# Keys of the first tile from plain fp32 operands, and key diagonals laid by transfers

## The edit

- Tile 0's keys, and the first half (two of four chunks) of its queries, are computed by plain fp32 matmuls from the unsplit weights in `stage` and from `x_raw`, an fp32 copy that DVE makes of the transposed tile: one matmul for each chunk in place of three.
- The four blocks of `k_diag` are laid by four SP transfers of 64 KB from `kT` in place of four ACT copies.
- The two 1 MB loads, the residual tiles and two bias rows are issued by ACT, at other places in the order.
- Who splits which weight, and the order of work on PE, DVE, ACT and POOL, change with it; on PE the output projection of tile 3 and its attention move ahead.

The diff, cut to its core:

```diff
-        ffn_ps, last_ffn_ps = [b0, b2, b3], [b0, b1]
-
-        x_in_ld, x_res_ld, v_out, v_ld, stored = (
-            sem(n, TILES) for n in ("x_in_ld", "x_res_ld", "v_out", "v_ld", "stored"))
...
-            def row(dst, src, ld):
-                sp.dma_start(dst[:], src.partition_broadcast(P)).then_inc(ld, 16)
...
-            def load_res(t):
-                sp.dma_start(x_res[t][:], res[t]).then_inc(x_res_ld[t], 16)
+            def keys_diagonal(t):
+                sp.wait_ge(kT_done, t + 1)
+                if t < 2:
+                    sp.wait_ge(k_zeroed[t], 1)
+                else:
+                    sp.wait_ge(s_mm, t - 1)
+                for r in range(QD):
+                    quad = slice(32 * r, 32 * r + 32)
+                    sp.dma_start(k_diag[t % 2][quad, r * E:(r + 1) * E], kT[quad, :]).then_inc(k_diag_ld[t], 16)
 
             def move_values(t):
 
@@ -183,20 +188,14 @@
             load_x(2)
             weight("v", wv, 0)
             weight("v", wv, 1)
-            row(bv_row, bv, bv_ld)
+            sp.dma_start(bv_row[:], bv.partition_broadcast(P)).then_inc(bv_ld, 16)
             load_x(3)
-            sp.wait_ge(w_lo_done["q"], PARTS["q"])
-            sp.dma_start(stage["f"][:], wf[0]).then_inc(w_ld["f"][0], 16)
-            sp.wait_ge(w_lo_done["k"], PARTS["k"])
-            sp.dma_start(stage["o"][:], wo[0]).then_inc(w_ld["o"][0], 16)
+            keys_diagonal(0)
+            keys_diagonal(1)
             move_values(0)
             move_values(1)
-            load_res(0)
-            load_res(1)
-            row(fb_row, fb, fb_ld)
-            row(bo_row, bo, bo_ld)
-            load_res(2)
-            load_res(3)
+            keys_diagonal(2)
+            keys_diagonal(3)
             move_values(2)
...
@@ -210,11 +209,25 @@
 
         @block.scalar
         def _(act):
+            def load_signs():
+                act.wait_ge(w_lo_done["q"], PARTS["q"])
+                act.wait_ge(q_mm, 1)
+                act.dma_start(stage["f"][:], wf[0]).then_inc(w_ld["f"][0], 16)
+
+            def load_out_weights():
+                act.wait_ge(w_lo_done["k"], PARTS["k"])
+                act.wait_ge(k_mm, 1)
+                act.dma_start(stage["o"][:], wo[0]).then_inc(w_ld["o"][0], 16)
+
+            def load_res(t):
+                act.dma_start(x_res[t][:], res[t]).then_inc(x_res_ld[t], 16)
+
+            def load_row(dst, src, ld):
+                act.dma_start(dst[:], src.partition_broadcast(P)).then_inc(ld, 16)
+
             def split_hi(n, part=0):
                 at = SPLITS[n][part]
                 act.wait_ge(w_ld[n][part if n != "o" else 0], 16)
-                if (n, part) == ("k", 1):
-                    act.wait_ge(w_hi_done["k"], 1)
...
@@ -235,12 +248,15 @@
                                bias=column(stat2[t], NEG_MEAN)).then_inc(yn_done[t], 1)
 
             def xT_high(t):
-                act.wait_ge(xT_tr, t + 1)
+                if t == 0:
+                    act.wait_ge(x_raw_done, 1)
+                else:
+                    act.wait_ge(xT_tr, t + 1)
                 if t >= 2:
                     act.wait_ge(q_mm, t - 1)
                     act.wait_ge(k_mm, t - 1)
                     act.wait_ge(v_mm, t - 1)
-                act.activation(xT_hi[t % 2], t_ps[:], ACT.Copy).then_inc(xT_hi_done, 1)
+                act.activation(xT_hi[t % 2], x_raw[:] if t == 0 else t_ps[:], ACT.Copy).then_inc(xT_hi_done, 1)
 
             def diagonal(t, dst, src, zeroed, src_done, read, done):
...
@@ -288,42 +301,46 @@
             act.wait_ge(half_done, 1)
             act.activation(warm[:], minus_half[:], ACT.Exp)
             xT_high(0)
+            split_hi("k", 0)
             split_hi("k", 1)
-            normal1(1)
             split_hi("q", 0)
             xT_high(1)
             split_hi("q", 1)
             split_hi("v", 0)
-            keys_diagonal(0)
             split_hi("v", 1)
             normal1(2)
+            load_signs()
+            load_out_weights()
             xT_high(2)
+            exponent(0)
+            load_res(0)
+            load_row(bo_row, bo, bo_ld)
+            load_res(1)
+            load_row(fb_row, fb, fb_ld)
             normal1(3)
-            keys_diagonal(1)
-            exponent(0)
             magnitudes()
+            exponent(1)
+            xT_high(3)
+            probs_diagonal(0)
             split_hi("o", 0)
             split_hi("o", 1)
-            xT_high(3)
-            exponent(1)
-            probs_diagonal(0)
...
-                    pool.wait_ge(k_diag_done, t)
+                    pool.wait_ge(k_diag_ld[t - 1], QD * 16)
                 biased(kT, k_raw, BK).then_inc(kT_done, 1)
...
             rstd1(0, shift=False)
-            split_lo(pool, "k", 0)
-            rstd1(1)
+            rstd1(1, shift=False)
             zeros(pool, k_diag[1], k_zeroed[1])
             key_bias(0)
             rstd1(2)
             query_bias(0)
-            split_lo(pool, "v", 1)
             key_bias(1)
+            query_bias(1)
             rstd1(3)
-            query_bias(1)
+            abs_sum()
             key_bias(2)
-            abs_sum()
+            abs_sum_rest()
             query_bias(2)
...
+            def x_as_is():
+                dve.wait_ge(xT_tr, 1)
+                dve.tensor_copy(x_raw[:], t_ps[:]).then_inc(x_raw_done, 1)
+
             def xT_low(t):
                 dve.wait_ge(xT_hi_done, t + 1)
-                dve.tensor_tensor(xT_lo[t % 2], t_ps[:], xT_hi[t % 2].bitcast(F32),
+                dve.tensor_tensor(xT_lo[t % 2], x_raw[:] if t == 0 else t_ps[:], xT_hi[t % 2].bitcast(F32),
...
@@ -556,39 +570,42 @@
             zeros(dve, p_diag[1], p_zeroed[1])
             stats1(0)
             normal1(0)
-            split_hi("k", 0)
+            x_as_is()
+            xT_low(0)
+            split_lo(dve, "k", 0)
             stats1(1)
-            xT_low(0)
+            normal1(1)
             split_lo(dve, "k", 1)
             split_lo(dve, "q", 0)
+            xT_low(1)
+            split_lo(dve, "q", 1)
             keys_T(0)
             stats1(2)
-            xT_low(1)
-            split_lo(dve, "q", 1)
             split_lo(dve, "v", 0)
             queries_T(0)
-            stats1(3)
             keys_T(1)
             queries_T(1)
+            stats1(3)
+            split_lo(dve, "v", 1)
             maxima(0)
             shifted(0)
             value_bias(0)
             xT_low(2)
+            maxima(1)
+            denominators(0)
+            shifted(1)
+            signs()
+            normalize(0)
             value_bias(1)
-            signs()
-            denominators(0)
-            maxima(1)
-            normalize(0)
-            shifted(1)
+            probs_T(0)
+            xT_low(3)
+            denominators(1)
             keys_T(2)
-            xT_low(3)
-            probs_T(0)
-            denominators(1)
+            normalize(1)
             queries_T(2)
-            normalize(1)
+            probs_T(1)
             split_lo(dve, "o", 0)
             keys_T(3)
-            probs_T(1)
             split_lo(dve, "o", 1)
             queries_T(3)
...
@@ -646,28 +663,33 @@
                 by_high(dst, hi, w_hi[n], ALL, True)
                 pe.wait_ge(lo_done, lo_count)
                 by_high(dst, lo, w_hi[n], ALL)
-                by_low(dst, hi, n, done)
+                by_low(dst, hi, n, ALL, done)
 
             def keep_warm(n):
                 for _ in range(n):
                     pe.matmul(cols(b3, 0), two_over_e[:], two_over_e[:], start=True, stop=True)
 
-            def hi_hi_front(dst, t, n):
-                pe.wait_ge(w_hi_done[n], 1)
+            def as_is(dst, n, part, done=None):
+
+                pe.wait_ge(w_ld[n][part], 16)
+                pe.wait_ge(x_raw_done, 1)
+                for c in (FRONT, BACK)[part]:
+                    last = pe.matmul(dst[:], cols(x_raw, c), chunk(stage[n], c), start=(c == 0), stop=(c == KC - 1))
+                if done is not None:
+                    last.then_inc(done, 1)
+
+            def hi_hi(dst, t, n, chunks, first=False):
+                pe.wait_ge(w_hi_done[n], PARTS[n])
                 pe.wait_ge(xT_hi_done, t + 1)
-                by_high(dst, xT_hi[t % 2], w_hi[n], FRONT, True)
-
-            def hi_hi_back(dst, t, n):
...
                 pe.wait_ge(xT_lo_done, t + 1)
-                by_high(dst, xT_lo[t % 2], w_hi[n], ALL)
-
-            def hi_lo(dst, t, n, done):
+                by_high(dst, xT_lo[t % 2], w_hi[n], chunks)
+
+            def hi_lo(dst, t, n, chunks, done):
                 pe.wait_ge(w_lo_done[n], PARTS[n])
-                by_low(dst, xT_hi[t % 2], n, done)
+                by_low(dst, xT_hi[t % 2], n, chunks, done)
 
             def query(t):
...
@@ -680,9 +702,11 @@
             def value(t):
                 pe.wait_ge(xT_hi_done, t + 1)
                 if t == 0:
-                    pe.wait_ge(w_hi_done["v"], PARTS["v"])
```

(155 more changed lines are left out.)

## The computation

```python
# x: (4, 1024, 512); 16 heads of 32 dimensions; all fp32
x = x + attention(layernorm(x))       # q, k, v, out projections 512 x 512, with biases
x = x + layernorm(x) @ bw.T + ffn_bias
# bw = where(w >= 0, 1, -1) * mean(abs(w), axis=1)
# attention:
q = rope(h @ Wq.T + bq); k = rope(h @ Wk.T + bk); v = h @ Wv.T + bv
qk = einsum('bshd,bstd->bsht', q, k) / sqrt(32)   # over the 16 heads of ONE token
att = softmax(qk); out = einsum('bsht,bstd->bshd', att, v)
out = swapaxes(out, 1, 2).reshape(B, S, E) @ Wo.T + bo
```

## The kernel as it stood

| | |
|---|---|
| time, two runs | 92.80 and 92.97 us, median 92.89 us |
| profiled execution | 92.07 us, its span on the slowest core 89.8 us |
| spans of the eight cores | 85.4 to 89.8 us |
| busy in the span | PE 85%, DVE 64%, POOL 53%, ACT 49% |
| chain that ended last, by engine | PE 36%, DMA 24%, DVE 12%, issue 8%, ACT 7%, POOL 6% |
| its largest parts | matmuls at line 636 17%, load of Wk 9%, load of `bo_row` 9%, store of the values 6% |

### Its profile

How to read it: one execution, slowest core, us unless ns; L and a number is a source line. 1 busy time by engine, 2 the same in 40 slices (tenths; PEclk the granted TensorE clock), 3 DMA queues, 4 the chain that set the end, 5 groups by cost and what they waited for, 6 DMA issues and landing times.

```text
span 89.8 us, 1516 instructions; the slowest of 8 cores (85.4 to 89.8 us)
## 1 busy us (share of the span) xinstructions
PE 76.3 (85%) x568; PEld 60.5 (67%) x568; DVE 57.9 (64%) x108; ACT 43.8 (49%) x65; POOL 47.4 (53%) x41
## 2 busy tenths in 40 slices
PE   5975299999997994999999999596899999997450
PEld 5964197887885863887886777473778678874340
DVE  4830563599767149959996530994997584089870
ACT  6002043959900198995999029369259581102000
POOL 7920199469499900029961999900256352328300
PEclk9999957999999999999999999999999999999999
DMA  2959999740498634543978112602700000200333
GB/s 24 166 159 319 329 269 346 250 168 0 157 270 234 274 117 78 163 66 54 257 93 311 44 68 67 98 20 106 115 1 7 0 0 0 111 5 0 117 122 112
DMA packets 12582, 11.44 MB, mean 127 GB/s; under 512 B 8864, under 2 KB 9248, under 8 KB 12320
## 3 DMA queue, kind: packets, MB, share of 16 engines
q1 hardware_dynamic: 12576, 11.36, 46.4%
HBM read 9.26 MB, written 2.10 MB: 126 GB/s over the span
## 4 chain that ended last, share of the span: by engine, by line
PE 36%; DMA 24%; DVE 12%; issue 8%; ACT 7%; POOL 6%; SPq 4%; POOLq 0%; DVEq 0%
PE b L636 17%; DMA stage_k<-in_wk 9%; DMA bo_row<-in_bo 9%; DMA v_mem<-v_b 6%; PE b L640 6%; PE b L653 3%; ACT p_diag L253 3%; POOL wv_lo L134 3%; PE b L750 2%; SPq L159 2%; PE o_ps L731 2%; PE t_ps L689 2%; ACT k_diag L253 2%; DVE stage_v L552 2%; POOL kT L349 2%
## 5 line engine op out<-in xcount | busy, mean ns | idle before, releaser
L253 ACT ACTIVATE k_diag<-kT 32x512 f32<-32x512 f32 x16 | 10.1, 628 | 5.3 <-POOL kT L349 5.2
L636 PE MATMUL b<-wk_hi,xT 128*128 128x512 f32 x32 | 9.4, 421 | 2.8 <-DVE wk_hi L429 2.8
L253 ACT ACTIVATE p_diag<-probT 32x512 f32<-32x512 f32 x16 | 10.1, 629 | 3.4 <-DVE probT L539 3.2
L349 POOL TENSOR_TENSOR kT<-k_raw,small 128x512 f32<-128x512 f32 x4 | 6.3, 1570 | 10.3 <-DVE k_raw L492 10.3
L387 POOL TENSOR_TENSOR x_res<-x_in,fb_row 128x512 f32<-128x512 f32 x4 | 5.1, 1287 | 12.0 <-DVE x_in L544 12.0
L653 PE MATMUL b<-two_over_e 128*128 128x128 f32 x46 | 8.6, 364 | 1.1 <-DVE two_over_e L555 1.1
L636 PEld LDWEIGHTS b<-wk_hi,xT 128*128 128x128 f32 x32 | 6.2, 201 | 4.4 <-DVE wk_hi L429 3.0
L653 PEld LDWEIGHTS b<-two_over_e 128*128 128x128 f32 x46 | 8.2, 274 | 1.2 <-DVE two_over_e L555 1.1
L636 PE MATMUL b<-wv_hi,xT 128*128 128x512 f32 x32 | 8.4, 404 | 0.6 <-POOL wv_lo L134 0.6
L636 PE MATMUL b<-wq_hi,xT 128*128 128x512 f32 x32 | 8.5, 398 | 0.0
L636 PE MATMUL b<-wo_hi,oT 128*128 128x512 f32 x32 | 8.4, 404 | 0.0
(11 more groups left out here) (72 smaller groups left out, 161.8 us busy)
## 6 DMA issues: line engine op xcount, KB each, us to landing
x_in<-in_x SPq DMA_DIRECT2D x4, 256.0 KB, 9.3
stage_k<-in_wk SPq DMA_DIRECT2D x2, 512.0 KB, 8.8
stage_q<-in_wq SPq DMA_DIRECT2D x2, 512.0 KB, 10.7
stage_v<-in_wv SPq DMA_DIRECT2D x2, 512.0 KB, 11.1
stage_q<-in_wf SPq DMA_DIRECT2D x1, 1024.0 KB, 7.6
stage_k<-in_wo SPq DMA_DIRECT2D x1, 1024.0 KB, 9.7
v_mem<-v_b SPq DMA_DIRECT2D x4, 256.0 KB, 2.0
v_t<-v_mem SPq DMA_DIRECT2D x4, 256.0 KB, 3.8
```

Source lines behind the costliest of these rows:

```text
L253: last = act.activation(dst[t % 2][quad, r * E:(r + 1) * E], src[quad, :], ACT.Copy)
L349: return pool.tensor_tensor(dst[:].rearrange("p (n h) -> p n h", h=H), src[:].rearrange("p (h n) -> p n h", h=H), small[:, at].unsqueeze(1 ...
L636: pe.matmul(dst[:], cols(x_part, c), chunk(w, c), start=(first and c == 0), stop=False)
```

## Timing with the edit

The edit cost 3.5% of the run time.

The changed kernel is slower: the ratio of its time to that of the kernel before is 1.035, with a 95% interval of 1.027 to 1.043. The medians of all executions are 96.5 us (12) and 92.5 us (10); the ratios leave out executions that are over 1.5% longer than the fastest of the same kernel or in which four of the cores lag at a lower granted clock, so that the 1.035 rests on three executions of the changed kernel (94.23 to 95.18 us), and the profiled one is not among them. The profiled execution took 96.42 us, its slowest core 94.4 us, and the eight cores 88.7 to 94.4 us.

The account below looks back on a forecast made before the run. PE, busy 85% of the span, was taken to set the pace. Gains of 0.3 + 0.5 (tile 1's scores) + 1.7 + 1.5 = 4.0 us, less 0.5 us, gave 89.4 us, range 86.9 to 92.3.

Parts of the forecast that it names:

- the size of the transfers: Before tile 0's scores: four key transfers in a row, beside loads, may take 3 to 4 us against 2.6 us of copies.
- Plain fp32: Tile 0's projections on PE: 1.1 us a chunk, about 1.5 us more work, but without waiting for a split.
- the 0.3 us forecast for that stretch: Scores of tile 0: little of the queries' earlier end, some 1.5 us, reaches them; gain 0.3 us.
- 1.7 and 1.5 us less 0.5 us: Waits before attentions largely go, 1.7 us; waits at the end go, 1.5 us; tile 3's attention, moved ahead, costs 0.5 us.
- The strongest way to the other side: Transfers take 5 us or more behind 1 MB loads, POOL's next key bias and every scores wait: 94.5 us.
- Slower by over 2%: Outcome for the whole kernel's time, chance 0.10, against 0.65 for faster by over 2% and 0.25 for within 2%.

## Looking back

### Why the prediction was wrong

**The main cause.** The forecast was 89.4 us, 0.96 of the time before; measured was a ratio of 1.035, slower. The change lays the key diagonals of each tile by four transfers of 64 KB within SBUF, and at the moment of tile 0's fourth transfer ACT begins to issue two loads of 1 MB. The transfer was issued 0.02 us behind the first load and took 7.7 us to land, where the median of the sixteen key transfers was 2.0 us, so TensorE stood for 7.2 us before the scores of tile 0 (5.5 to 7.6 us on the eight cores). With the key diagonals laid by ACT copies again, and everything else as changed, the kernel took 0.973 of the time of before.

**The step that failed** is the size of the transfers. The prediction put them at 3 to 4 us, "as the values' store did", against 2.6 us of copies. Measured from the end of the keys (21.4 us) to the scores (31.1 us) it was 9.7 us: 1.9 us until the fourth issue and 7.7 us to its landing. The figure came from a row that ran beside other traffic: the store of a tile's values, 256 KB in 3.7 us, was issued at 34.6 us, and by the table of issues the two 1 MB loads of the kernel before (issued at 21.4 and 21.8 us, landing after 7.6 and 9.7 us) were over by 31.5 us. A row of the same table came nearer: a load of 17 KB, issued among the loads of weights, took 10.2 us. Here a transfer's time was set by what was queued with it more than by its own size.

The runs showed this directly. With the loads held back until tile 0's transfers had landed, the same transfer took 2.0 us and the wait before tile 0's scores fell to 1.6 us; but the fourth transfer of tile 1, now issued behind the loads, took 9.3 us, and the time was 1.059 of before. With the two loads cut to an eighth, the time fell to about 0.99 of before. The Trainium skill, "DMA: Bandwidth & Descriptors", section "Queues, rings and completion order", says that each DMA engine goes round between the queues it has work for and drains a whole packet of descriptors from one before it switches. The landings of the changed kernel fit a turn that lasts for the whole load: the transfer landed at 31.0 us, the load ahead of it at 30.8 us, the second load only at 33.7 us. How much of a load one packet holds is not shown, and tile 1's four transfers, issued behind both loads when these were held back, landed 2.7 to 6.0 us behind the first load, on both sides of the second. The same page of the Trainium skill, section "Issuing engines are not separate DMA queues", says that what different engines issue ends on the same DMA engines; the trace agrees, since SP's transfer waited on ACT's load.

**What the prediction did not count** is that the wait costs more than itself. The granted clock was 0.72 in the 6 us behind it: the scores took 1.93 us for 1.08, the first eight value matmuls 2.80 for 2.14, 1.5 us together. "TensorE: Matmul & The Clock Gate" of the Trainium skill, Part 1, says that an idle TensorE falls back to 1.2 GHz; the trace agrees, since the mean granted clock was already 0.76 in the 7.1 us without a matmul. Nor did it count that the key transfers stand in SP's fixed order behind the moves of values. On the slowest core the store of tile 1's values took 6.7 us to land (3.4 to 4.7 us on the others), tile 2's transfers went 1.7 us after their keys were ready, and TensorE waited 2.3 us. Where the 1 MB loads had been put behind the key transfers of two tiles, that wait was 7.2 us, and it fell to 3.0 us when tile 2's transfers were moved ahead of tile 1's values.

**What held.** Plain fp32 was put at 1.1 us for a chunk and measured 0.98 us, and it ends the projections sooner: PE was ready for tile 0's scores at 23.9 us against 26.2 us. With ACT copies the fp32 products were worth 1.5 us (89.19 against 90.65 us), more than the 0.3 us forecast for that stretch; there the scores wait 0.9 us for the queries and not for the keys' diagonals.

The gains behind the scores of tile 2 were forecast at 1.7 and 1.5 us less 0.5 us, that is 2.7 us. They measured 2.7 us (39.3 us from there to the last addition before, 36.6 us after), and that the numbers meet is luck: the second fall of the clock, which was not forecast, took 1.5 us of it. The waits of 1.2 and 1.0 us before the attentions and of 0.8 and 1.0 us at the end, 4.0 us in all, are gone from the changed kernel. Those before the attentions depend on ACT being free. With the copies back they returned (2.0 us, and 1.2 us before tile 3's); with transfers and the loads cut to an eighth, where PE was hardly late, they stayed away (0.3 us at most).

**The chances.** The strongest way to the other side was transfers of 5 us or more behind the 1 MB loads, priced at 94.5 us. Its cause was the right one, and the executions behind the ratio took 94.2 to 95.2 us. Its path was right only in part: it had PE waiting at every scores, and PE waited at those of tile 0 and, on one core, of tile 2; the next key bias on POOL did wait, 6.4 us. Slower by over 2% was given 10%, because no row that ran beside a load had been asked for its time.

**What stays open.** The kernel with copies and split operands is at 0.990 of before; how much of that 1% is the order on PE and how much the loads issued by ACT was not taken apart. It is not shown why the store of tile 1's values took longer on the slowest core, nor why a load of 128 KB took up to 4.2 us.

### What to carry to other kernels

Before a copy on an engine is replaced by a transfer, ask what is in the DMA queues at the moment of its issue, and size it by a row that ran beside that traffic: a 64 KB transfer took 2.0 us alone and 7.7 us when issued just behind a 1 MB load. Freeing an engine by transfers on the critical path is a poor trade when that engine was not the limit there; in the kernel before, ACT's copies of tile 0's keys were over at 22.9 us, 3.3 us ahead of the scores. In the two runs that held the loads back, the wait moved to the next transfer that met the traffic, so either all small transfers of the stretch are kept clear of it, or the copy stays on an engine.

### What the runs showed of the hardware

- A transfer of 64 KB issued by SP 0.02 us behind a 1 MB load issued by ACT landed with that load (31.0 and 30.8 us, and 0.2 to 0.3 us behind it on all eight cores), though the two are issued by different engines. It took 7.7 us where the median of the sixteen key transfers was 2.0 us; one issued 3.9 us behind the first of two such loads took 9.3 us.
- Beside a load of 128 KB the same transfer landed 0.2 to 0.4 us behind that load on all eight cores (2.7 to 4.5 us after its issue).
- Transfers of 64 KB occupied SP's queue for about 0.6 us each (issued at 22.13 and 22.76 us in the run with the loads held back), so four in a row are 1.9 us before the last is on its way.
- The length of one wait did not tell whether the clock would fall. With the loads behind two tiles' key transfers and tile 2's ahead of tile 1's values, waits of 3.0, 2.4 and 2.1 us before tile 2's scores were followed by scores at the lower level (1.91 to 1.94 us), waits of 2.5 and 2.2 us on two other cores were not (1.08 us, granted clock 1.00). In the kernel before, two waits of 0.8 and 1.0 us near the end came ahead of a stretch at a granted clock of 0.5 on two of the eight cores.
